# Fetching a streamed matrix through one queue in whole pieces with two slots, in place of half pieces in four slots from two queues

**Trace summary.** How to read it: one execution, slowest core, us unless ns; L and a number is a source line. 1 busy time by engine, 2 the same in 40 slices (tenths; PEclk the granted TensorE clock), 3 DMA queues, 4 the chain that set the end, 5 groups by cost and what they waited for, 6 DMA issues and landing times.

```text
span 1949.0 us, 23956 instructions
## 1 busy us (share of the span) xinstructions
PE 1726.5 (89%) x6278; PEld 1087.3 (56%) x6278; DVE 1487.4 (76%) x2404; ACT 601.4 (31%) x549; POOL 1336.6 (69%) x1208
## 2 busy tenths in 40 slices
PE   2999999999999999999999999999677777777772
PEld 2655555555555555555555555556565555555551
DVE  0878899999989999999999999998765445444441
ACT  1322222222222212222222222122255555555550
POOL 0476667877786787677777867877726676666776
PEclk9999999999999999999999999999779888998885
DMA  9799999999999999999999999997544343333432
GB/s 224 240 322 321 325 315 309 334 332 300 325 338 322 317 324 332 314 313 331 332 312 315 332 322 321 317 333 218 147 76 52 47 54 51 47 52 48 52 40 26
DMA packets 365554, 459.69 MB, mean 236 GB/s; under 512 B 33736, under 2 KB 361984, under 8 KB 365504
## 3 DMA queue, kind: packets, MB, share of 16 engines
q1 hardware_dynamic: 196848, 231.95, 40.7%
q10 hardware_dynamic: 136528, 204.39, 32.6%
q0 software_dynamic: 32128, 22.76, 8.9%
HBM read 428.48 MB, written 30.52 MB: 236 GB/s over the span
## 4 chain that ended last, share of the span: by engine, by line
PE 39%; DVE 22%; POOL 14%; issue 13%; DMA 8%; ACTq 2%; POOLq 1%; ACT 0%; DVEq 0%; SPq 0%
PE bank L775 23%; DVE adjT L946 12%; POOL out_rows L727 11%; DMA out_rows<-spare,place_now 8%; PE bank L788 4%; PE bank L783 4%; PE bank L785 4%; DVE xn L934 4%; POOL expert_regions L654 1%; DVE rows L999 1%; POOL adj_rest L645 1%; DVE ln_stats L922 1%; ACTq L375 1%; PE bank L762 1%; PE bank L384 1%
## 5 line engine op out<-in xcount | busy, mean ns | idle before, releaser
L946 DVE STREAM_TRANSPOSE adjT<-nat 128x3328 f32<-128x3328 f32 x238 | 834.3, 3543 | 87.7 <-PE bank L788 87.7
L645 POOL TENSOR_TENSOR adj_rest<-adjT,adj_high 128x512 fp32r<-128x512 f32 (+1 forms) x600 | 732.8, 1254 | 214.1 <-ACT adj_high L547 214.1
L775 PE MATMUL bank<-adjT,h_rows 128*128 128x512 f32 (+1 forms) x1920 | 831.1, 586 | 2.5 <-DVE h_rows L917 1.8
L775 PEld LDWEIGHTS bank<-adjT,h_rows 128*128 128x128 f32 x1920 | 359.7, 191 | 414.9 <-issue 403.2
L547 ACT ACTIVATE adj_high<-adjT 128x2560 fp32r<-128x2560 f32 (+1 forms) x120 | 274.9, 2291 | 795.4 <-PE bank L788 795.4
L727 POOL DMA_INDIRECT out_rows<-spare,place_now x188 | 324.0, 1723 | 172.7 <-DMA out_rows<-spare,place_now 93.3
L783 PE MATMUL bank<-adj_high,h_high 128*128 128x512 f32 (+1 forms) x600 | 279.0, 465 | 0.0
L788 PE MATMUL bank<-adj_rest,h_high 128*128 128x512 f32 (+1 forms) x600 | 234.6, 391 | 3.2 <-POOL adj_rest L645 1.9
L785 PE MATMUL bank<-adj_high,h_rest 128*128 128x512 f32 (+1 forms) x600 | 231.6, 386 | 0.0
L1188 DVE TENSOR_TENSOR spare<-bank,weight_now 128x512 f32<-128x512 f32 x47 | 32.5, 692 | 247.4 <-POOL weight_now L721 234.0
L654 POOL DMA_INDIRECT expert_regions<-rows,dest x158 | 159.1, 1007 | 41.1 <-issue 40.0
(11 more groups left out here) (141 smaller groups left out, 1606.4 us busy)
## 6 DMA issues: line engine op xcount, KB each, us to landing
nat<-in_adj SPq DMA_DIRECT2D x468, 416.0 KB, 7.8
nat<-in_adj ACTq DMA_DIRECT2D x468, 416.0 KB, 8.0
spare<-expert_regions SPq DMA_DIRECT2D x47, 260.0 KB, 2.9
xin<-in_x SPq DMA_DIRECT2D x19, 256.0 KB, 9.3
out_rows<-x SPq DMA_DIRECT2D x19, 256.0 KB, 11.1
out_rows<-spare,place_now POOLq DMA_INDIRECT x188, 3.4
h_rows<-in_L_gnn_item_feat ACTq DMA_DIRECT2D x4, 736.0 KB, 23.8
expert_regions<-rows,dest POOLq DMA_INDIRECT x158, 5.9
```

Source lines behind the costliest of these rows:

```text
L645: pool.tensor_tensor(adj_rest[:, i % TS, WHOLE + j, 0:k.n], adjT[:, i % TS, WHOLE + j, 0:k.n], adj_high[:, j, 0:k.n].bitcast(F32), ALU.sub ...
L775: pe.matmul(acc[k.s][:, 0:k.n], h_rows[:, i * KP + j, :], adjT[:, i % TS, j, 0:k.n], start=(i == 0 and j == 0), stop=False)
L946: dve.transpose(adjT[:, i % TS, :, a * BLK:b * BLK].rearrange("p k (r a) -> p r k a", a=BLK), nat[:, s, 0:b - a, :].rearrange("p r (k j) - ...
```

**Timings so far.**

- time, median of 3 runs: 1955.09 us (1951.07 to 1961.04)
- span of the profiled execution: 1949.0 us (it is one of the executions, and is read beside the median, not in its place)
- PE (TensorE matmuls) busy: 1726.5 us, 89%
- DVE (VectorE) busy: 1487.4 us, 76%
- POOL (GpSimd) busy: 1336.6 us, 69%
- ACT (ScalarE) busy: 601.4 us, 31%
- transfers: 459.69 MB, mean 236 GB/s

**Task.**

```python
# x (10000,128), adj (10000,10000), item_feat (10000,128), E = 8 experts, H = 512
h = item_feat @ W_item.T + b_item
b = layernorm(x) @ W_user.T + b_user
x = x + relu(adj @ h + b)                      # 400 MB of adj are read once
xt = layernorm(x)
top_p, top_idx = top_k(softmax(xt @ Wr + br), 2)
weights = top_p / top_p.sum(-1)
xn = (xt - mean(xt)) * rsqrt(var(xt) + 1e-5)   # then per expert: * ln_g[e] + ln_b[e]
y[e] = gelu(xe @ W1[e] + b1[e]) @ W2[e] + b2[e]
x = x + sum over the two picks of weights * y[pick]
```

**Patch.** Only the SP queue fetches the matrix. Each transfer brings one group of 32 partitions of a whole piece, four transfers a piece in place of eight, and `nat` has two slots of a whole piece in place of four of a half; the memory is the same. A slot is filled again once both halves of its piece have been turned, and each transpose of a half now waits for all four transfers of the piece. The first piece is issued ahead of the small constants.

```diff
-    NAT = 4
+    NAT = 2
...
-        nat = sb("nat", [P, NAT, HR, J])
+        nat = sb("nat", [P, NAT, R, J])
...
         def halves(k, i):
-            for n in (2 * i, 2 * i + 1):
-                a = n % 2 * HR
-                yield n % NAT, n + 1, n // NAT + 1, a, min(a + HR, k.n // BLK)
-
-        def load_adj(eng, k, i, ranges):
-
+            for a in (0, HR):
+                yield i % NAT, i // NAT + 1, a, min(a + HR, k.n // BLK)
+
+        def load_adj(eng, k, i):
+
+            after(eng, adj_turned, k.c * (2 * PIECES) + 2 * (i + 1 - NAT))
             rows = k.rows(adj)
-            for s, n, _, a, b in halves(k, i):
-                after(eng, adj_turned, k.c * (2 * PIECES) + (n - NAT))
-                for g in ranges:
-                    eng.dma_start(nat[g * BLK:(g + 1) * BLK, s, 0:b - a, :],
-                                  rows[a * BLK:b * BLK, g * GI + i * J:g * GI + (i + 1) * J]
-                                  .rearrange("(r a) j -> a r j", a=BLK)).then_inc(nat_loaded[s], 16)
+            for g in range(NG):
+                eng.dma_start(nat[g * BLK:(g + 1) * BLK, i % NAT, 0:k.n // BLK, :],
+                              rows[:, g * GI + i * J:g * GI + (i + 1) * J]
+                              .rearrange("(r a) j -> a r j", a=BLK)).then_inc(nat_loaded[i % NAT], 16)
...
             load_features(sp, range(NG), (1,))
+            load_adj(sp, At(0, 0, 0), 0)
             sp.wait_ge(par_zero, 1)
...
                 for i in range(PIECES):
-                    if k.there:
-                        load_adj(sp, k, i, (0, 1))
+                    if k.there and not (k.fixed and k.c == 0 and i == 0):
+                        load_adj(sp, k, i)
...
             load_features(act, range(NG), (2,))
-            load_adj(act, At(0, 0, 0), 0, (2, 3))
             for q in range(NQ):
-                if q == 6:
-                    load_adj(act, At(0, 0, 0), 1, (2, 3))
-
...
-                    if i < PIECES - 2 and k.there:
-                        load_adj(act, k, i + 2, (2, 3))
-                    if i >= PIECES - 2 and nxt.there:
-                        load_adj(act, nxt, i + 2 - PIECES, (2, 3))
...
-                        for s, n, loads, a, b in halves(k, i):
-                            dve.wait_ge(nat_loaded[s], (k.c * (2 * PIECES // NAT) + loads) * (16 * NG))
+                        for s, loads, a, b in halves(k, i):
+                            dve.wait_ge(nat_loaded[s], (k.c * (PIECES // NAT) + loads) * (16 * NG))
                             dve.transpose(adjT[:, i % TS, :, a * BLK:b * BLK].rearrange("p k (r a) -> p r k a", a=BLK),
-                                          nat[:, s, 0:b - a, :].rearrange("p r (k j) -> p r k j", j=BLK)
+                                          nat[:, s, a:b, :].rearrange("p r (k j) -> p r k j", j=BLK)
                                           ).then_inc(adj_turned, 1)
```

More of the change, by code:

```diff
@@ L68, in graph_moe_kernel @@
     FEAT_PARTS = [(0, 8), (8, 32), (32, KT)]
-    assert D == P and GI * NG == KT * P and KP * PIECES == KT and 2 * PIECES % NAT == 0 and PIECES % TS == 0
+    assert D == P and GI * NG == KT * P and KP * PIECES == KT and PIECES % NAT == 0 and PIECES % TS == 0
     K = 2
@@ L87, in graph_moe_kernel @@
         nat_at = -(-nc.sbuf_base // 32) * 32
-        adjT_at = nat_at + NAT * HR * J * 4
+        adjT_at = nat_at + NAT * R * J * 4
         h_at = adjT_at + TS * KP * U * 4
@@ L185, in graph_moe_kernel @@
         x_hi = placed("x_hi", [P, 2, U], nat_at + (2 * EH + 8 * H) * 4)
-        assert 2 * EH + 8 * H + 2 * U <= NAT * HR * J and 2 * EH + 2 * U <= (KT + 1) * D
+        assert 2 * EH + 8 * H + 2 * U <= NAT * R * J and 2 * EH + 2 * U <= (KT + 1) * D
         assert 2 * EH + 2 * HC * U + U <= TS * KP * U
@@ L525, in step @@
             def step(k):
-                k1, k2, nxt = k.back(1), k.back(2), k.back(-1)
+                k1, k2 = k.back(1), k.back(2)
                 for i in range(PIECES):
-                    if i < PIECES - 2 and k.there:
-                        load_adj(act, k, i + 2, (2, 3))
-                    if i >= PIECES - 2 and nxt.there:
-                        load_adj(act, nxt, i + 2 - PIECES, (2, 3))
                     if i == 0 and k1.there:
@@ L910, in _ @@
                         dve.wait_ge(nat_loaded[0], 16 * NG)
-                        dve.wait_ge(nat_loaded[1], 16 * NG)
-                    ins = dve.transpose(adjT[:, 0, j, :], nat[:, 0:2, :, :].rearrange("p s r j -> p (s r) j")
-                                        [:, :, j * BLK:(j + 1) * BLK])
+                    ins = dve.transpose(adjT[:, 0, j, :], nat[:, 0, :, j * BLK:(j + 1) * BLK])
             ins.then_inc(adj_turned, 2)
```

**Forecast.** The prediction took TensorE to bound the matrix product, with VectorE close behind. From 1955 us it added 18 for late pieces and took off 3 at the start: 1970 us, 8 in 10 within 1946 to 2032.

**Outcome.** The kernel now needs 31.1% more time.

| | before | after |
|---|---|---|
| time, median | 1954.41 us (1951.07 to 1961.04, 4 runs) | 2565.19 us (2556.41 to 2569.31, 4 runs) |
| span of the profiled execution | 1949.0 us | 2563.2 us |

The ratio is 1.3113, with a 95% interval of 1.3094 to 1.3133. It became 31% slower, 611 us by the medians and 614.2 us by the spans of the profiles.

What follows compares the result with a forecast made beforehand.

Steps and rivals of the forecast that it cites:

- At the 354 GB/s of the densest stretch 3.4 MB take 9.6 us: Matrix product, refill of a slot: one piece's transfer time; with about 2 us for issue, back 19 us after its transpose began.
- 20.9 us were to be had: Matrix product: transposes two pieces apart start 20.9 or 23.8 us apart, so the refill just fits, with 2 us to spare.
- The prediction's own rival on the slow side: Matrix fetch: one queue moves only 300 GB/s, a piece takes 11.3 us, 120 cost 72 us, 2027 us; no separate chance.
- The coarser slots, charged with 18 us: Matrix product, twenty chunks: late refills of whole-piece slots cost 0 to 2 us a chunk, say 0.9, 18 us in all.
- a late piece is paid in full: Matrix product, from the piece at 835.03 us: VectorE works without a pause for three pieces, so lateness there costs time.
- way to no loss: Matrix product: room ahead of the transposes takes up every late piece, leaving the start's gain, 1952 us; within 0.5% had 0.33.
- The start, 3 us back: Kernel start: ScalarE no longer issues the matrix loads that held it 3.49 us before its first conversion; 3 us gained.
- The reserve that the prediction made: Kernel start: the 3 us come back unless features land later because a whole piece competes with them.
- TensorE sets the pace: Matrix product, twenty chunks: TensorE is busy for 299.76 of 300 us at full clock, VectorE close behind with 279.55.

**Why the prediction was wrong.**

The kernel took 2565 us, where 1970 us was forecast. The direction was right (slower), the size and the main cause were not.

**The main cause, which the prediction did not have.** Every matrix transfer writes 32 partitions, which lie in one half of the memory's 128, and one half takes some 220 GB/s. Before, SyncE's (SP's) queue wrote partitions 0 to 63 while ScalarE's (ACT's) wrote 64 to 127, and the two together moved 321 GB/s, which was all that TensorE used, and 388 GB/s in a stretch early on. With one queue the transfers come one behind the other, so nearly always only one half is written at a time, and the rate falls to 220 GB/s. The product phase moved its bytes at 321 GB/s in 1303 us; at 220 GB/s the same bytes take 1303 x 321 / 220 = 1901 us, and 1908 us were measured. Shown by three runs: with each transfer spread over all 128 partitions, still from one queue in whole pieces, the kernel took 1949.7 us; with transfers of 64 partitions that stay in a half, 2556 us at 219 GB/s; and with the four slots and two queues of before, but the partitions shared out so that both queues write the same half at the same time, 2360 us. This last is two thirds of the loss; that the queues drift apart and so at times write both halves would explain the rest, but that is argued and not shown.

**The step that failed: "At the 354 GB/s of the densest stretch 3.4 MB take 9.6 us".** It took the rate of two queues, each in its own half of the partitions, for the rate of one. With that rate gone, a piece takes 15.5 us and not 9.6, while TensorE uses one up in about 10.7 us, so it must wait for most pieces, whatever the slots. In the prediction's own terms the refill would be back 25 us after the first transpose of its slot began (7.2 + 2 + 15.5) and not after 19, where 20.9 us were to be had. The prediction's own rival on the slow side, one queue that moves only 300 GB/s and 2027 us, was the right kind of doubt with a guessed number. The trace before had the number: while ACT's queue fetched alone, from 44 to 56 us, the rate was 208 GB/s with the transfers busy all the time. Multiplied out as above (1303 x 321 / 208 = 2011 us for the phase, 708 us more), it would have led to some 2660 us, 4% too high but the right story.

**The coarser slots, charged with 18 us.** The sum took it that a late piece is paid in full where VectorE works without a pause. With two queues that step failed as well, and the slots cost nothing. With two queues and whole pieces in two slots the kernel took 1948.8 us against 1955.5 us, ratio 0.9959 (0.9947 to 0.9971). Pieces did come up to 3.2 us late for VectorE, but TensorE was busy for 299.7 of 300 us all the same, so there was room enough between a transpose's end and TensorE's need. That was the "way to no loss" that the prediction named, and with two queues it held. What the slots cost with one queue no run shows by itself.

**The start, 3 us back.** The prediction gave 3 us back because ScalarE no longer issues matrix loads. That came true in the run with the loads spread over 128 partitions: ScalarE's first conversion began at 34.79 us in place of 38.44, and the first transpose of a whole piece in one go at 66.7 us in place of 69.8. In the changed kernel that transpose began at 81.0 us, 11.2 us late. ScalarE's first conversion came at 42.04 us against 38.44, since the issue of its feature loads was held up longer, and TensorE then waited 5.4 us for features against 0.8. The reserve that the prediction made, unless the features land later, came true, but the competing whole piece alone was not the reason: in the run with 128 partitions a transfer the loads were issued in the same order, and nothing came late. It is the low rate of one half again.

**TensorE sets the pace.** Right before the change. After it, TensorE's busy time reads 1929 us against 1726.5 for the same 6278 matmuls, which is not more work: its granted clock, 1.00 (2.4 GHz) in the product before, averaged 0.87 to 0.90 there, so that a part of each stretch ran at the lower level of 1.2 GHz, while TensorE's plain matmuls stood idle for 319 us in all waiting for transposes. The clock isn't the cause: the transposes waited 515 us for the matrix and no longer for TensorE, for which they had waited 87.7 us before.

Open stays what makes up the 73 us between one queue with whole pieces in two slots (2565 us) and one queue with halves in four (2492 us). The size of a transfer is not it: with two whole slots and transfers of 416 KB that stayed in one half for four transfers on end, the kernel took 2556 us. Keeping the two whole slots and putting the four transfers in the order of partitions 0, 64, 32, 96, so that the halves change as often as with four slots, took 2497 us, some 60 to 70 us less. So most may be in how often the halves change and not in the slots, but no run changes the slots of one queue alone.

**What to carry to other kernels.**

Ask of every transfer which partitions it writes, and which others are under way at that time: one queue with 32 or 64 partitions within 0 to 63 or within 64 to 127 moved 208 to 232 GB/s here, and only a transfer over both halves, or two queues in different halves, gave the 320 or so that TensorE needed (up to 388). Before a stream is moved from two queues to one, look in the trace for a stretch where one queue runs alone with the same shape of transfer, and use that rate; a mean with both running says nothing of one. A DMA share above 90% stood in both profiles and didn't tell which of them was held up by the transfers; the flat GB/s line and the engine that waited for the data did. More and smaller slots helped little there: with half pieces in four slots one queue moved 225 to 230 GB/s in place of 218 to 220.

**What the runs showed of the hardware.**

One queue reached 318 to 330 GB/s with 128 partitions a transfer at a DMA share of 0.88 to 0.91. Two queues of 32-partition transfers had a share of 1.01 to 1.02 for 321 to 325 GB/s with 416 KB a transfer, and of 0.93 to 0.95 for 323 to 324 GB/s with 832 KB. Going from 32 to 64 partitions in a half left the rate at 219 to 220 GB/s in the first two windows of 300 us. The Trainium skill's page "SBUF — State Buffer", section "Door 1: The DMA port swizzle", has about 218 for either, and the runs agree.

Within one queue, neighbouring transfers in different halves gained little: 224 to 232 GB/s in place of 218 to 220 in the windows of 300 us from 300 to 1800 us, or 3 to 5%. Two queues in opposite halves moved 321 GB/s where one queue moved 218 to 232, and with halves in four slots taking the second queue away made the kernel 27% slower (ratio 1.2735).

The same page of the Trainium skill, in its section "Can I just issue two DMAs to hit both halves?", says that two transfers in different halves serialise and gain only 6%. The Trainium skill's page "DMA: Bandwidth & Descriptors", section "Issuing engines are not separate DMA queues", says that issuing from several engines saves only the sequencer's issue time. The measurements agree within one queue. With two queues they differ, and they decide.
